# Expert products of an expert-choice layer taken from float32 operands directly

## What was changed

The weights of an expert are loaded straight into a ring of four slots of plain float32, each with its own semaphore, and are not split. The staging buffer is no longer used by this phase: four experts are loaded at its start where two were, and the load of expert e waits until the last layer of expert e - 4 is done. The gathered tokens are copied once from PSUM; ReLU is applied once, in float32. Each layer has 4 products of float32 operands where it had 12 of float32r. VectorE is left with the scaling in the loop, and GpSimd with the two kinds of indirect DMA.

```diff
-        w_hi = sb("w_hi", [P, R, WC], F32R)
-        w_lo = sb("w_lo", [P, R, WC], F32R)
+        w = sb("w", [P, R, WC])
...
-        a_his = sb("a_hi", [P, 3, 2, KD * GT], F32R)
-        a_los = sb("a_lo", [P, 3, 2, KD * GT], F32R)
-        act_fs = sb("act_f", [P, 2, 2, KD * GT])
+        acts = sb("acts", [P, 3, 2, KD * GT])
...
             def load_weights(e):
-                if e >= 2:
-                    wait_weights(sp, e - 2)
-                for n, w in enumerate((w1_in, w2_in, w3_in)):
-                    sp.dma_start(raw(e)[:, bass.ts(n, KD * D)].rearrange("p (c o) -> p c o", c=KD),
-                                 w[e].rearrange("(c p) o -> p c o", p=P)).then_inc(raw_in[e % 2], 16)
-
-            for e in range(2):
+                reach(sp, y_done, e - R + 1)
+                for n, w_ap in enumerate((w1_in, w2_in, w3_in)):
+                    sp.dma_start(w[:, e % R, bass.ts(n, KD * D)].rearrange("p (c o) -> p c o", c=KD),
+                                 w_ap[e].rearrange("(c p) o -> p c o", p=P)).then_inc(w_in[e % R], 16)
+
+            for e in range(R):
                 load_weights(e)
...
-            for e in range(2, E1):
+            for e in range(R, E1):
                 load_weights(e)
...
             def layer(e, n):
-                hi_ready, lo_ready = (in_hi, in_lo) if n == 0 else (h_hi[0], h_lo[0])
                 if n == 0:
-                    wait_weights(pe, e)
-                pe.wait_ge(hi_ready, e + 1)
-                reach(pe, h_lo[n], e - 1)
+                    pe.wait_ge(w_in[e % R], 48 * (e // R + 1))
+                pe.wait_ge(relu_done[0] if n else in_copied, e + 1)
+                reach(pe, relu_done[n], e - 1)
                 dst = h_bank[n][e % 2]
...
-                pe.wait_ge(lo_ready, e + 1)
-                for m in range(KD):
-                    for kd in range(KD):
-                        wh, _ = weights(e, n, kd, m * P, m * P + P)
-                        mm = pe.matmul(dst[:, bass.ts(m, GT)], wh, al[:, bass.ts(kd, GT)], start=False,
-                                       stop=(kd == KD - 1), skip_group_check=True)
+                        mm = pe.matmul(dst[:, bass.ts(m, GT)], weights(e, n, kd, m * P, m * P + P),
+                                       act_in(n, e)[:, bass.ts(kd, GT)], start=(kd == 0), stop=(kd == KD - 1))
                 mm.then_inc(h_done[n], 1)
 
             def last_layer(e):
-                pe.wait_ge(h_lo[1], e + 1)
+                pe.wait_ge(relu_done[1], e + 1)
                 reach(pe, y_ready, e - 1)
...
-                        for i, (x, w) in enumerate(((ah, wh), (al, wh), (ah, wl))):
-                            mm = pe.matmul(y_bank[e % 2][:, bass.ts(q, D)], x[:, cols], w, start=(kd == 0 and i == 0),
-                                           stop=(kd == KD - 1 and i == 2))
+                        mm = pe.matmul(y_bank[e % 2][:, bass.ts(q, D)], act_in(2, e)[:, cols], weights(e, 2, kd, 0, D),
+                                       start=(kd == 0), stop=(kd == KD - 1))
...
-            split_weights(0)
             act.wait_ge(nmax_done, 1)
...
-            input_lo(0)
-            for s in range(E1 + 2):
-                if R <= s + 1 < E1:
-                    weights_lo(s + 1)
-                if s + 1 < E1:
-                    input_lo(s + 1)
-                if s < E1:
-                    hidden_lo(s, 0)
-                if 1 <= s <= E1:
-                    hidden_lo(s - 1, 1)
-                if s >= 2:
-                    weigh(s - 2)
+            for e in range(E1):
+                weigh(e)
...
-            for e in range(R):
-                pool.wait_ge(w_hi_done, e + 1)
-                pool.tensor_tensor(w_lo[:, e % R, :], raw(e), w_hi[:, e % R, :].bitcast(F32),
-                                   ALU.subtract).then_inc(w_lo_pool, 1)
             pool.wait_ge(logits_done, B)
             pool.wait_ge(xn_sent, 16 * B)
             pool.wait_ge(choice_made, 2)
```

More of the change, by code:

```diff
@@ L1346, in reach @@
                 engine.wait_ge(semaphore, count)
-        def raw(e):
-            return pr.stage[:, (e % 2) * WC:(e % 2) * WC + WC]
         rows = sb("rows", [P, Q, E1], U32)
         gatew = sb("gatew", [P, Q, E1])
-        w_hi = sb("w_hi", [P, R, WC], F32R)
-        w_lo = sb("w_lo", [P, R, WC], F32R)
+        w = sb("w", [P, R, WC])
         wg, bg, first_row, bias = pr.wg, pr.bg, pr.first_row, pr.bias
@@ L1381, in expert_choice_phase, with act_in @@
             xT = early.enter_context(nc.sbuf_tensor("f1.xT", [P, 2, KD, S], F32))
-        a_his = sb("a_hi", [P, 3, 2, KD * GT], F32R)
-        a_los = sb("a_lo", [P, 3, 2, KD * GT], F32R)
-        act_fs = sb("act_f", [P, 2, 2, KD * GT])
+        acts = sb("acts", [P, 3, 2, KD * GT])
         xg = sb("xg", [P, XR, Q, D])
[L1387 to L1394, removed]
+        def act_in(n, e):
+            return acts[:, n, e % 2, :]
         xn_dve, xn_pool, xn_sent = sem("xn_dve"), sem("xn_pool"), sem("xn_sent")
         tr_done, xT_copied, logits_done = sem("tr_done"), sem("xT_copied"), sem("logits_done")
-        raw_in = [sem("raw_in0"), sem("raw_in1")]
-        w_hi_done, w_lo_pool, w_lo_dve = sem("w_hi_done"), sem("w_lo_pool"), sem("w_lo_dve")
+        w_in = [sem(f"w_in{n}") for n in range(R)]
         step, vals_done, nmax_done, exp_done = sem("step"), sem("vals_done"), sem("nmax_done"), sem("exp_done")
@@ L1406, in expert_choice_phase @@
         xg_in = [sem(f"xg_in{s}") for s in range(XR)]
-        in_T, in_hi, in_lo = sem("in_T"), sem("in_hi"), sem("in_lo")
-        h_done, relu_done, h_hi, h_lo = ([sem(f"{nm}{n}") for n in range(2)]
-                                         for nm in ("h_done", "relu_done", "h_hi", "h_lo"))
+        in_T, in_copied = sem("in_T"), sem("in_copied")
+        h_done, relu_done = ([sem(f"{nm}{n}") for n in range(2)] for nm in ("h_done", "relu_done"))
         y_done, y_ready = sem("y_done"), sem("y_ready")
@@ L1431, in wait_xn @@
             reach(engine, xn_pool, sum(by_pool(v) for v in range(i + 1)))
[L1433 to L1438, removed]
         @block.sync
@@ L1457, in _ @@
                              pr.x[:, b * NT:(b + 1) * NT, :]).then_inc(x_written, 16)
-            for e in range(2, E1):
+            for e in range(R, E1):
                 load_weights(e)
             sp.wait_ge(bias_in, 48)
-            for s in range(2):
-                sp.wait_ge(raw_in[s], 48 * E1 // 2)
+            for k in range(R):
+                sp.wait_ge(w_in[k], 48 * E1 // R)
         @block.tensor
@@ L1481, in turn @@
                 pe.wait_ge(xg_in[e % XR], (e // XR + 1) * 16 * Q)
-                reach(pe, in_lo, e - 1)
+                reach(pe, in_copied, e - 1)
                 for kd in range(KD):
@@ L1490, in weights @@
                 base = (n * KD + kd) * D
-                return w_hi[:, e % R, base + lo:base + hi], w_lo[:, e % R, base + lo:base + hi]
+                return w[:, e % R, base + lo:base + hi]
             def layer(e, n):
-                hi_ready, lo_ready = (in_hi, in_lo) if n == 0 else (h_hi[0], h_lo[0])
                 if n == 0:
-                    wait_weights(pe, e)
-                pe.wait_ge(hi_ready, e + 1)
-                reach(pe, h_lo[n], e - 1)
+                    pe.wait_ge(w_in[e % R], 48 * (e // R + 1))
+                pe.wait_ge(relu_done[0] if n else in_copied, e + 1)
+                reach(pe, relu_done[n], e - 1)
                 dst = h_bank[n][e % 2]
-                ah, al = a_hi(n, e), a_lo(n, e)
-                first = True
                 for m in range(KD):
                     for kd in range(KD):
[L1504 to L1508, removed]
-                pe.wait_ge(lo_ready, e + 1)
-                for m in range(KD):
-                    for kd in range(KD):
-                        wh, _ = weights(e, n, kd, m * P, m * P + P)
-                        mm = pe.matmul(dst[:, bass.ts(m, GT)], wh, al[:, bass.ts(kd, GT)], start=False,
-                                       stop=(kd == KD - 1), skip_group_check=True)
+                        mm = pe.matmul(dst[:, bass.ts(m, GT)], weights(e, n, kd, m * P, m * P + P),
+                                       act_in(n, e)[:, bass.ts(kd, GT)], start=(kd == 0), stop=(kd == KD - 1))
                 mm.then_inc(h_done[n], 1)
             def last_layer(e):
-                pe.wait_ge(h_lo[1], e + 1)
+                pe.wait_ge(relu_done[1], e + 1)
                 reach(pe, y_ready, e - 1)
@@ L1521, in last_layer @@
                     pe.wait_ge(choice_made, 4)
-                ah, al = a_hi(2, e), a_lo(2, e)
                 for q in range(Q):
                     for kd in range(KD):
-                        wh, wl = weights(e, 2, kd, 0, D)
                         cols = slice(kd * GT + q * P, kd * GT + q * P + P)
-                        for i, (x, w) in enumerate(((ah, wh), (al, wh), (ah, wl))):
-                            mm = pe.matmul(y_bank[e % 2][:, bass.ts(q, D)], x[:, cols], w, start=(kd == 0 and i == 0),
```

(16 more changed lines are left out.)

## What the kernel has to compute

```python
def _L1_ffn_ref(x, Wg, bg, w1, b1, w2, b2, w3, b3):
    logits = jnp.einsum('bsd,de->bse', x, Wg) + bg
    probs = jax.nn.softmax(logits, axis=-2)
    pv = jnp.transpose(probs, (0, 2, 1))
    vals, idx = jax.lax.top_k(pv, K)             # each expert picks 64 tokens of each batch
    bidx = jnp.arange(B)[:, None, None]
    tok = x[bidx, idx]
    ...
    h = jax.nn.relu(jnp.einsum('bekd,edo->beko', tok, w1) + b1b)
    h = jax.nn.relu(jnp.einsum('bekd,edo->beko', h, w2) + b2b)
    h = jnp.einsum('bekd,edo->beko', h, w3) + b3b
    out = h * vals[..., None]
    return jnp.zeros((B, S, O), x.dtype).at[bidx, idx].add(out)
    ...
x = x + _L1_ffn_ref(_layernorm(x, axis=-1), ...)
```

## Baseline

| what | value |
| --- | --- |
| time, median of 3 runs | 1123.03 us (1121.16 to 1123.42) |
| time of the profiled execution | 1124.07 us |
| span of the profiled execution | 1122.3 us |
| mean granted TensorE clock | 0.941 of full speed |
| busy over the span: PE, PEld, DVE, ACT, POOL | 89%, 80%, 67%, 47%, 49% |
| last phase, 940 to 1123 us: first indirect add issued at | 1010.95 us |
| 1020 to 1040 us: PE, DVE, ACT, POOL busy of 20 us | 14.89, 11.17, 9.78, 16.53 us |
| the same stretch: granted clock | 0.79 |
| indirect add L1738 on POOL, x32 | 57.9 us busy, mean 1809 ns |
| indirect gather L1730 on POOL, x32 | 37.2 us busy, mean 1163 ns |
| VectorE work in the loop: L1636 x32, L1627 x12, L1632 x16 | 22.2, 21.1, 11.0 us |
| weight load of 256 KB, x48 | 3.9 us median to landing |

### One profiled run, no edit

The page is one execution under the profiler, slowest core; times in us unless marked ns, Lnnn a source line. Parts: engine busy times, 40 slices in busy tenths (PEclk is TensorE's granted clock), DMA queues, the critical chain, the costliest instruction groups (busy, mean ns, idle before and its releaser), DMA issues. The chain is left out here.

```text
span 1122.3 us, 19535 instructions
## 1 busy us (share of the span) xinstructions
PE 995.1 (89%) x7144; PEld 896.3 (80%) x7144; DVE 753.5 (67%) x1589; ACT 528.2 (47%) x1096; POOL 545.2 (49%) x572
## 2 busy tenths in 40 slices
PE   7899999559999999999999799999999997357783
PEld 5688999437899999999998599999999996157772
DVE  3388888585676676666744577777777776657652
ACT  3465665244333343333322555656656554346661
POOL 1167779692010011002000266776776777468885
PEclk9899999869999999999999799999999998768887
DMA  9000000040220201202200000000000003937764
GB/s 287 2 1 2 1 1 1 2 150 1 76 75 2 75 9 68 75 0 76 75 2 6 3 1 1 1 2 1 1 2 1 1 1 106 306 113 172 177 130 47
DMA packets 49446, 57.68 MB, mean 51 GB/s; under 512 B 5000, under 2 KB 45520, under 8 KB 49360
## 3 DMA queue, kind: packets, MB, share of 16 engines
q1 hardware_dynamic: 43216, 48.15, 13.6%
q0 software_dynamic: 6144, 8.39, 4.5%
HBM read 43.95 MB, written 12.58 MB: 50 GB/s over the span
## 5 line engine op out<-in xcount | busy, mean ns | idle before, releaser
L1058 ACT ACTIVATE f0.hid<-banks,f0.b 128x512 f32<-128x512 f32 x128 | 88.3, 690 | 229.2 <-PE banks L935 226.1
L952 PE MATMUL banks<-f0.w_hi,f0.h_hi 128*128 128x256 f32 x512 | 145.8, 285 | 0.0
L952 PE MATMUL banks<-f0.w_hi,f0.h_lo 128*128 128x256 f32 x512 | 142.5, 278 | 0.0
L952 PE MATMUL banks<-f0.w_lo,f0.h_hi 128*128 128x256 f32 x512 | 142.2, 278 | 0.0
L92 POOL TENSOR_TENSOR wait_carry<-one 128x1 f32<-128x1 f32 x35 | 7.8, 223 | 269.8 <-DVE f0.xn L1124 148.3
L1143 DVE CAST f0.h_hi<-f0.hid 128x512 fp32r<-128x512 f32 x128 | 56.0, 437 | 122.0 <-ACT f0.hid L1058 121.7
L705 POOL TENSOR_TENSOR a1.pT_lo<-a1.pT,a1.pT_hi 128x640 fp32r<-128x640 f32 x64 | 100.4, 1569 | 73.9 <-ACT a1.pT L566 73.9
L935 PE MATMUL banks<-f0.xT_hi,f0.w_hi 128*128 128x512 f32 x256 | 101.2, 395 | 8.5 <-DVE f0.w_lo L1137 8.5
L935 PE MATMUL banks<-f0.xT_hi,f0.w_lo 128*128 128x512 f32 x256 | 101.8, 398 | 0.0
L935 PE MATMUL banks<-f0.xT_lo,f0.w_hi 128*128 128x512 f32 x256 | 101.4, 396 | 0.0
L952 PEld LDWEIGHTS banks<-f0.w_hi,f0.h_hi 128*128 128x128 f32 x512 | 96.3, 188 | 5.3 <-issue 1.1
(11 more groups left out here) (254 smaller groups left out, 3067.7 us busy)
## 6 DMA issues: line engine op xcount, KB each, us to landing
stage<-f_w SPq DMA_DIRECT2D x16, 1024.0 KB, 6.3
stage<-f_w SPq DMA_DIRECT2D x48, 256.0 KB, 3.9
x_res<-x_in SPq DMA_DIRECT2D x4, 1024.0 KB, 11.2
xn_rows<-f1.xn SPq DMA_DIRECT2D x4, 1024.0 KB, 4.9
out<-x_res SPq DMA_DIRECT2D x4, 1024.0 KB, 10.1
stage<-a_wqT SPq DMA_DIRECT2D x1, 1024.0 KB, 5.7
stage<-a_wo SPq DMA_DIRECT2D x1, 1024.0 KB, 8.1
a0.w_next<-a_wk SPq DMA_DIRECT2D x1, 768.0 KB, 8.0
```

The source lines that it names most:

```text
L952: mm = pe.matmul(y_of(i, t), ht[:, i % RING, bass.ts(t, P)], w2_of(wt, j, f), start=(f == 0 and n == 0 and t % 2 == 0), stop=(f == FT - 1 ...
L1058: act.activation(hid[:, i % 2, :], h_bank[i % 2][:], ACT.Gelu, bias=b1[:, j, f:f + 1]).then_inc(gelu_done, 1)
```

## Timing with the edit

Faster: a run takes 1.1% less time than it did.

The changed kernel takes 1112.81 us (median of 5 runs, 1104.49 to 1114.32), the kernel before 1123.42 us beside it (1121.16 to 1127.66): 10.6 us less, a ratio of 0.9886 with a 95% interval of 0.9855 to 0.9918, which leaves out 1.00. The profiled execution took 1104.49 us with a span of 1102.3 us, the shortest of the five, so it must be read with care; a second profile is among the experiments.

A forecast was written before the change was run, and what follows sets the result against it. The prediction took GpSimd's queue of indirect DMAs, not TensorE, to bound the last phase. Its terms, 2 - 5 - 6 = -9 us, gave 1114 us; it predicted 1115 us, between 1105 and 1128.

The forecast's parts named there:

- The mechanism forecast: Last phase: GpSimd's queue of indirect DMAs, not TensorE, sets its end, from first add to last; TensorE stays hidden, little slack.
- The step on the choice of tokens: Ahead of the loop: VectorE operations of 3.76 and 2.09 us shrink without GpSimd's weight subtractions; about 5 us go.
- The step on the loop: Expert loop: GpSimd's adds, 1.81 us in the mean, take 1.55 when VectorE is quiet; at most 14 us, counted as 6.
- The step on TensorE: Expert layers: four float32 products take 1.8 us against 1.41; pipe fill grows by 2 us, an expert needs 5.8 against 4.7.
- The way to a slower kernel: Expert loop: weight loads set the pace, 8.5 us a step, clock falling in waits, end about 1134 us; chance of slower 0.14.

## Looking back

### Why the prediction was right

Forecast were 1115 us, between 1105 and 1128, by a sum of -9 us: 5 us less before the first gather, 6 less in the expert loop, 2 more to fill TensorE's pipe. Measured were 1112.8 us and -10.6 us. Between the second profiled executions of the two kernels the three terms were 4.9 and 8.2 us less and 2.2 more, with 0.6 more at the end. The mechanism forecast is the one that the runs show; one term was too small by 2.2 us.

**The main cause.** VectorE's subtractions with two SBUF inputs (the split of weights and activations into hi and lo parts) held up GpSimd, whose queue of indirect gathers and adds sets the pace of the expert loop; the change removes them. With subtractions of the old sizes put back into the changed kernel, into tiles nobody reads, the kernel took 1121.4 us; with the same subtractions in the same places, but one input in PSUM, it took 1112.3 us. In the first the ten experts from the first add to the end of the gathers took 73.2 us (76.7 and 72.9 in two profiles before the change), in the second 65.2 us (64.5 and 64.7 in the changed kernel). In the first all 18 adds and gathers that started with at least 0.2 us of a subtraction left were longer, in the second none of 16. The mean add was 1714 ns against 1588. The Trainium skill, in "SBUF — State Buffer", section "Who interferes with whom", states that a VectorE instruction with two SBUF inputs contends with a GpSimd instruction that reads SBUF, and one with a single SBUF input outside the two-port modes does not. The two runs agree. The same section of the Trainium skill reports a probe in which a VectorE `tensor_tensor`, the kind of instruction that these subtractions are, did not stall a DMA; for the indirect DMAs of this kernel that does not hold where the subtraction has two SBUF inputs: in the kernel before an add grew from 1.58 to 3.00 us.

**The step on the choice of tokens, "about 5 us go": right.** Two small VectorE operations took 3.76 and 2.09 us beside GpSimd's weight subtractions and take 0.60 and 0.22 us without them. From the logits to the first gather it took 26.0 to 26.1 us before and 21.1 after. With the GpSimd subtractions alone put back it took 27.1 us; there one small operation took 6.2 us in place of 0.3, until both of them were over, and the other was not held.

**The step on the loop, "at most 14 us, I count 6": right in kind, too small.** The loop gained 8.2 us between the second profiles of the two kernels and 12.2 between the first. The forecast multiplied the lengthening of a mean add and gather by all 32 of each (at most 14 us), and took it down to 6 because part of it would lie off the chain; no row stood behind the 6. But GpSimd goes from one indirect DMA to the next with 0.3 us between them, so all of it inside the ten experts counts, and most of it lay there: 11.9 of 12.7 us in the first profile. Some luck helped: that profile held GpSimd up for longer than the second of the same kernel, where the adds and gathers were 9.0 us longer in sum, so too large a bound met too large a discount. The pace was forecast at 7.1 us an expert and measured at 6.45; undisturbed it is 1.62 + 1.58 + 1.02 + 0.98 and four gaps of 0.3 us, 6.4 us.

**The step on TensorE, "the pipe's fill grows by 2 us": right.** A layer of four float32 products takes 1.73 us (forecast 1.8), of twelve float32r products 1.41. The way from the first gather to the first add grew from 21.3 to 23.5 us between the second profiles, but only from 21.2 to 22.1 between the first, where the changed kernel had a granted clock of 0.78 on that way; in its second profile it was 0.73. So the 2 us of the forecast fit the lower clock, and at the higher one it was 0.9 us. With three float32r products put in place of each float32 one it was 21.4 us, and the loop kept its pace though the granted clock fell from 1.00 to 0.91 in it. So the new form of the products is a loss in the change, not its gain.

**The way to a slower kernel, weights that set the pace at 8.5 us an expert: did not come about.** The only wait for a weight load that the trace of the changed kernel names is of 0.2 us, and the second profile names none.

**What stays open.** The gain from GpSimd's subtractions is shown in the trace up to the first gather. In the whole time their return gave 1116.8 us against 1114.5, which is no clear difference. In its profile the 6.0 us lost before the first gather are followed by 1.2 us less to the first add, at a granted clock of 0.77 in place of 0.73, and by 2.0 us more in the tail. There TensorE had waited 2.1 us for a gather, the granted clock was 0.85 over the next 10 us, two layers took 5.1 us in place of 3.5, and three pairs of adds then waited 1.8 to 2.4 us for their results. Which access of an indirect DMA meets VectorE's second input no run shows.

### What to carry to other kernels

Where GpSimd issues indirect DMAs on the critical path, look at what VectorE does at the same time: if equal indirect instructions have unequal durations, lay the two timelines side by side, and see whether each long one starts inside a VectorE operation with two SBUF inputs. Such an operation can be dropped, or given a PSUM input, which cost nothing here; moving it to another time was not tried. And work taken from two engines that looked idle enough (VectorE 67% and GpSimd 49% busy) was worth 13 us, while the 1.0 us an expert that TensorE's three layers became longer cost 2.2 us in the fill and nothing in the loop.

### What the runs showed of the hardware that was not expected

- One GpSimd subtraction of 128x1536 after the other, without a pause, held a VectorE operation that takes 0.28 us until both were over: it took 6.23 us and ended 0.1 us after the second of them, not between them.
- An indirect gather or add on GpSimd that begins during a two-input subtraction is longer by nearly the whole rest of it (1.05 us for 1.17 left, 1.44 for 1.56, 0.32 for 0.44), whether the subtraction takes 1.75 or 0.69 us. One that is already running when the subtraction begins keeps its duration (an add of 1.62 us, 0.40 us into which a subtraction of 1.76 us began).
- Executions of the same code reached the last phase between 939.6 and 947.5 us. The earliest one had a granted clock of 1.00 between 640 and 660 us, the start of the second attention phase, where the others had 0.91 to 0.96.
